# Cross-attention scores in four row tiles at a time, keys projected once per KV head, bias tables laid out per partition, and two buffers for the parts of x

## The chip, the cores and the metric

The kernel runs on the 8 cores of one Trainium2 chip. Every core takes 8 of the 64 sequences (4 groups of 2) and works alone; nothing is exchanged. The metric is the device time of the slowest core, in microseconds (us). The hardware profile that is read below is of core 5, the slowest in the profiled execution.

## The reference

One decoder layer, post-norm, on x of 64 x 128 x 256 (fp32), cut to what is computed:

```python
q, k, v = (einsum('bsd,hpd->bhsp', x, w) + b for w, b in ...)        # 16 heads of 64
attn = softmax(q @ k^T / sqrt(64), axis=2)                           # over the query axis
x = layernorm(x + concat(attn @ v) @ l_w.T + l_b)

q = (x @ Wq) -> 16 heads of 16;  k = ctx @ Wk, v = ctx @ Wv -> 4 KV heads of 16, each shared by 4 query heads
scores = q @ k^T / 4 + w * log1p(|ct_i - ct_j|) + (1 - mask) * -1e9  # ct = cumsum(session_deltas)
x = layernorm(x + (softmax(scores) @ v) @ Wo)

h = square(relu(x @ W_fc.T));  y = h @ W_proj.T                      # 256 -> 1024 -> 256
five spiking steps on y (threshold 1, beta 0.9), mean of the spikes
x = layernorm(x + spikes)
```

## The kernel before

A core goes through 4 groups of 2 sequences (T = 256 tokens). Each of the three stages of a group (self-attention, cross-attention, feed-forward) is cut into 8 pieces of work. One software pipeline runs over all of them: a loop over `n` from 0 to 61 stands on each engine, and `turn(task, n, lag, every)` calls a task in step n if n minus its lag is the number of one of its pieces. Self-attention of group g starts at step 8g, its cross-attention scores at 8g+10, its feed-forward at 8g+21, so that the work of three groups lies side by side in the middle, and only cross-attention and feed-forward are left after step 33. Each engine runs its own list strictly in the order in which the calls stand inside the loop; semaphores tie the engines together. What comes first inside a step is therefore a choice written by hand in these lists (lines 572 to 589 for TensorE, 734 to 757 for ScalarE, 938 to 963 for VectorE, 1017 to 1023 for GpSimd).

PSUM has eight banks: two for scores (`SS`; the first halves hold self-attention scores, the second halves cross-attention scores), and one each for `QK` (projections and almost everything else), `PT` (transposed weights), `HC` (feed-forward hidden in its first half, attention context in its second), `PV`, `Y1`, `Y2`. `use_bank(name, read, count)` makes TensorE wait until the last user of a bank has been read out, and puts down who must have read the new one.

Precision: fp32 operands that matter are split in a high and a low fp32r part, and a product is three matmuls (low x high, high x low, high x high), in `product3` (line 351) and `add_product3` (line 356). Unsplit fp32 matmuls appear in the profile as two instructions each.

Names and lines that the prediction touches:

- SyncE's list of loads (292 to 321): x, weight pieces (256 KB each, in the order of `PIECE_ORDER`), `values_bias_in` (288, the value bias for all partitions out of one 1 KB row with `partition_broadcast`), and the rest.
- `weight_hi`/`weight_lo` (596, 767): the split of a weight piece on ScalarE and VectorE. Pieces 0 to 2 are split ahead of the loop, in order with everything else on these engines.
- `keep_warm` (371): matmuls on constants; 12 ahead of the loop, 8 ahead of the second self-attention scores (407), 8 ahead of each of the last two `x2_transposed`.
- `keys`, `queries`, `scores_x`, `weights_T`, `weighted_values` (458 to 530): cross-attention on TensorE. Here `wk2` holds each KV head's weights four times, so the keys of a group are 2 x 256 columns. `scores_x` handles one of 8 units of a group: two KV heads, each with 32 rows of contraction, 256 columns, three matmuls.
- `maxima_x` (872) on VectorE adds the time bias to a unit's scores and takes row maxima, 4 instructions of 128 x 128; `exponentials_x` (678) on ScalarE; `sums_x` (885); `weights_normed` (1001) on GpSimd; `weights_copy` (685) on ScalarE takes the transposed weights out of `PT`.
- `x_part` (600) and `next_x_rest` (968) write the two parts of the next group's x over those of this one, after its last projection.
- `norm_self` (801): the first layer norm; its result is transposed in `x1_transposed` (476), copied (669), and projected by `queries`.

## Time and profile before

| | |
|---|---|
| time, median of 3 runs (range) | 312.97 us (311.62 to 312.98) |
| the profiled execution's own time | 314.08 us |
| its span on core 5 (first to last instruction) | 311.5 us |
| spans of the 8 cores | 304.8 to 311.5 us |
| TensorE busy / ScalarE / VectorE / GpSimd | 282.6 / 215.6 / 171.5 / 93.6 us |
| share of the chain that ended last: TensorE / VectorE / ScalarE | 73% / 12% / 7% |
| mean granted TensorE clock, core 5 | 0.965 |
| moved by DMA | 13.10 MB, mean 42 GB/s |

The span is what the trace shows; 2.6 us of the execution's time lie around it. The chain follows the last instruction back through whatever released each step. Busy shares are an average over the whole program, and the pipeline's stages differ: about 12 us of start, a long middle in which three groups overlap, and a tail from about 235 us in which ever fewer tasks are left.

### The profile page before, as it was taken

The page shows a single profiled execution, that of the slowest core. Times are in us where ns is not written, and L with a number is a line of the kernel's source. Part 1 is how long each engine was busy: PE and PEld are TensorE (multiplying, and loading weights), DVE is VectorE, ACT ScalarE, POOL GpSimd, SP SyncE. Part 2 cuts the span into 40 slices and gives each one's busy share as a digit, 9 for nine tenths or more (in the row PEclk, how much of TensorE's full clock was granted, in tenths as well). Part 3 has the DMA queues.
Part 4 walks back from the last instruction along what each step waited for, and adds up shares of the span by engine and source line. Part 5 has one row for each costly group of instructions (what it writes and reads, how often), then busy time and mean ns, then how long its engine had stood idle before and what let it go on. Part 6 is the DMA issues. An engine that isn't in the chain of part 4 may idle for free.

```text
span 311.5 us, 6915 instructions; the slowest of 8 cores (304.8 to 311.5 us)
## 1 busy us (share of the span) xinstructions
PE 282.6 (91%) x2360; PEld 243.5 (78%) x2360; DVE 171.5 (55%) x625; ACT 215.6 (69%) x817; POOL 93.6 (30%) x113
## 2 busy tenths in 40 slices
PE   8699999788999999999999999999988988996960
PEld 8698888577887977797888798989866776795950
DVE  2346566764344574463455744734466883765665
ACT  4568787486779866876977777669857758853640
POOL 1023152013225222222553033334340534651430
PEclk9899999997999999999999999999999998998895
DMA  6989621300000020000000100000000000000000
GB/s 114 241 177 335 209 72 49 93 11 2 0 2 1 20 75 29 1 2 0 2 18 3 67 2 2 1 3 0 2 1 2 0 35 2 1 2 34 3 34 34
DMA packets 8962, 13.10 MB, mean 42 GB/s; under 512 B 1888, under 2 KB 3424, under 8 KB 8928
## 3 DMA queue, kind: packets, MB, share of 16 engines
q1 hardware_dynamic: 8928, 12.67, 14.4%
q8 instruction: 19, 0.31, 0.4%
q14 instruction: 15, 0.12, 0.1%
HBM read 11.61 MB, written 1.05 MB: 41 GB/s over the span
## 4 chain that ended last, share of the span: by engine, by line
PE 73%; DVE 12%; ACT 7%; issue 3%; DMA 2%; POOL 1%; SPq 1%; DVEq 0%; ACTq 0%
PE bank_qk L351 18%; PE bank_y L356 13%; PE bank_hc L351 6%; PE bank_scores L415 6%; PE bank_hc L425 5%; PE bank_scores L356 5%; PE bank_pt L509 4%; PE bank_y L351 3%; PE bank_qk L485 3%; DMA pT<-in_weights 2%; ACT p_sb L681 2%; PE bank_pv L526 2%; DVE bn L776 2%; PE bank_pv L535 2%; DVE p_sb L879 2%
## 5 line engine op out<-in xcount | busy, mean ns | idle before, releaser
L979 POOL TENSOR_TENSOR vn<-v_sb,rsum 128x256 f32<-128x256 f32 x32 | 22.7, 710 | 133.9 <-DVE rsum L820 133.9
L681 ACT ACTIVATE p_sb<-p_sb,negmax 128x128 f32<-128x128 f32 x128 | 49.5, 389 | 7.0 <-DVE negmax L879 7.0
L631 ACT ACTIVATE e_sb<-bank_scores,negmax 128x128 f32<-128x128 f32 x128 | 45.4, 372 | 0.7 <-DVE negmax L814 0.5
L879 DVE CUSTOM_DVE_ANT_0 p_sb<-bank_scores,tbias 128x128 f32<-128x128 f32 x128 | 29.5, 287 | 26.5 <-PE bank_scores L356 22.5
L1011 POOL TENSOR_TENSOR h_lo<-h_sb,h_hi 128x256 fp32r<-128x256 f32 x32 | 26.3, 823 | 57.2 <-ACT h_hi L711 21.4
L1003 POOL TENSOR_TENSOR p_sb<-p_sb,rsum 128x512 f32<-128x512 f32 x32 | 33.3, 1039 | 13.8 <-DVE rsum L887 13.8
L814 DVE TENSOR_REDUCE negmax<-bank_scores 128x4 f32<-128x512 f32 x32 | 22.0, 689 | 12.4 <-PE bank_scores L415 12.1
L415 PE MATMUL bank_scores<-q_sb,k_sb 64*128 64x128 f32 x256 | 22.9, 297 | 5.1 <-ACT k_sb L622 3.3
L351 PE MATMUL bank_qk<-x_hi,wqk_lo 128*128 128x256 f32 x112 | 25.5, 309 | 1.6 <-DVE q_lo L869 1.0
L631 ACT ACTIVATION_READ_ACCUMULATOR e_sb<-bank_scores,negmax 128x1 f32 x128 | 26.9, 210 | 0.0
L415 PEld LDWEIGHTS bank_scores<-q_sb,k_sb 64*128 64x128 f32 x256 | 16.9, 186 | 12.0 <-issue 5.9
L706 ACT ACTIVATE relu_sb<-bank_hc 128x256 f32<-128x256 f32 x28 | 10.8, 384 | 19.4 <-PE bank_hc L351 19.1
L681 ACT ACTIVATION_READ_ACCUMULATOR p_sb<-p_sb,negmax 128x1 f32 x128 | 24.1, 188 | 0.0
L351 PE MATMUL bank_qk<-x_hi,wqk_hi 128*128 128x256 f32 x112 | 22.8, 285 | 0.0
L351 PE MATMUL bank_qk<-x_lo,wqk_hi 128*128 128x256 f32 x112 | 22.7, 285 | 0.0
L425 PE MATMUL bank_hc<-e_sb,vn 128*64 128x128 f32 x256 | 21.0, 285 | 0.6 <-ACT relu_sb L706 0.6
L356 PE MATMUL bank_y<-wpj_hi,h_lo 128*128 128x256 f32 x64 | 20.9, 326 | 0.6 <-POOL h_lo L1011 0.5
L834 DVE TENSOR_TENSOR ctx_lo<-bank_hc,ctx_hi 128x256 fp32r<-128x256 f32 x32 | 13.5, 423 | 14.1 <-ACT ctx_hi L638 13.9
L620 ACT ACTIVATE q_sb<-bank_qk,qb_scaled 128x256 f32<-128x256 f32 x28 | 13.5, 482 | 9.8 <-PE bank_qk L351 9.7
L351 PEld LDWEIGHTS bank_qk<-x_hi,wqk_lo 128*128 128x128 f32 x112 | 17.7, 196 | 3.2 <-DVE q_lo L869 1.5
L509 PE MATMUL bank_pt<-ident_sb,p_sb 128*128 128x128 f32 x128 | 20.1, 280 | 0.0
L688 ACT COPY pT<-bank_pt 128x512 f32<-128x512 f32 x32 | 18.8, 589 | 1.7 <-PE bank_pt L509 1.7
(174 smaller groups left out, 775.1 us busy)
## 6 DMA issues: line engine op xcount, KB each, us to landing
pT<-in_weights SPq DMA_DIRECT2D x5, 256.0 KB, 5.4
x_raw<-in_xT SPq DMA_DIRECT2D x4, 256.0 KB, 3.7
c_raw<-in_cT SPq DMA_DIRECT2D x4, 256.0 KB, 2.9
x<-in_weights SPq DMA_DIRECT2D x4, 256.0 KB, 4.6
x_res<-in_x SPq DMA_DIRECT2D x4, 256.0 KB, 2.7
out<-result SPq DMA_DIRECT2D x4, 256.0 KB, 2.0
y_sb<-in_weights SPq DMA_DIRECT2D x3, 256.0 KB, 5.7
vb_sb<-in_v_b SPq DMA_DIRECT2D x4, 128.0 KB, 7.8
```

The costliest lines, as they stand in the source:

```text
L351: last = pe.matmul(dst, w[wp](c), m[mp](c), start=(t == 0), stop=(t == len(terms) - 1))
L356: mm = pe.matmul(dst, w[wp], m[mp], start=first and t == 0, stop=last and t == 2, skip_group_check=True, **tile)
L415: last = pe.matmul(SS[:, hh, tok], k_sb[rows, i % 2, tok], q_sb[rows, i % 2, tok], start=True, stop=True)
L425: last = pe.matmul(HC[rows, T + b * P:T + (b + 1) * P], vn[:, i % 2, b, rows], e_sb[:, i % 2, hh, b, :], start=True, stop=True)
L509: last = pe.transpose(PT[:, h * P:(h + 1) * P], p_sb[:, j % 2, h, :], ident_sb[:, :])
L631: last = act.activation(e_sb[:, i % 2, hh, b, :], SS[:, hh, b * P:(b + 1) * P], ACT.Exp, bias=negmax1[:, i % 2, n:n + 1], accum_out=sums1[ ...
L681: last = act.activation(p_sb[:, j % 2, h, :], p_sb[:, j % 2, h, :], ACT.Exp, scale=-1.0, bias=negmax2[:, j % 2, h:h + 1], accum_out=sums2[ ...
L814: dve.tensor_reduce(negmax1[:, i % 2, :].rearrange("p (h b) -> p h b", h=2), SS[:, :, S1_COLS].rearrange("p h (b q) -> p h b q", b=G), AX. ...
L879: last = dve.tensor_tensor_reduce(p_sb[:, j % 2, h, :], SS[:, h // 2, T + h % 2 * P:T + (h % 2 + 1) * P], tbias[:, g % 2, b, :], -1.0, LAR ...
L979: pool.tensor_tensor(vn[:, i % 2, :, :].rearrange("p b (h d) -> p b h d", h=2), v_sb[:, i // 2 % 2, :, i % 2 * P:(i % 2 + 1) * P].rearrang ...
L1003: pool.tensor_tensor(p_sb[:, j % 2, :, :], p_sb[:, j % 2, :, :], rsum2[:, j % 2, :].unsqueeze(2).to_broadcast([P, REP, P]), ALU.mult)\
L1011: pool.tensor_tensor(h_lo[:, k % H_BUFS, :], h_sb[:, k % H_BUFS, :], h_hi[:, k % H_BUFS, :].bitcast(F32), ALU.subtract).then_inc(h_ready, 1)
```

## The change

- Loads: the value bias, the output bias, the mask and the time-bias weight come from DRAM arrays that already hold a row for each of the 128 partitions, in place of one row read by `partition_broadcast`. The third weight piece is issued ahead of the first value bias, and the small bias `qk_b` after the first piece.
- The third projection (`qk_proj` with i = 2) stands ahead of the scores of step 2; the 8 constant matmuls that stood there are gone.
- x's two parts have two buffers, so `x_part` waits for the projections of the group before the last one only; it and `next_x_rest` move from lag 7 to lag 5.
- Keys: `wk2` holds each KV head twice, the projection gives 128 rows x 256 columns, once; kz_hi and kz_lo are half as wide. The query weights are reordered so that all four KV heads of one half of their query heads lie in one 128-row tile.
- Scores: one call handles a quad, that is two units: four row tiles of 32 rows, one for each KV head, term by term, into `HC`'s first half, `PT`'s first half and the two second halves of `SS`. There are 4 calls per group, in even steps. The maxima of both units follow one another in one step; p, its maxima and sums have four buffers in place of two.
- Queries go to `SS` (second halves) in place of `QK`, and stand later in step 10; `x1_transposed` moves from the end of step 9 to after `context_self` in step 10; `v_proj` moves ahead of `ffn_up`; ScalarE's `weights_copy` moves ahead of `qk_copy`.

```diff
+QUADS = UNITS // 2
+P_BUFS = 4
-        x_hi, x_lo = sb("x_hi", [DC, T], F32R), sb("x_lo", [DC, T], F32R)
+        x_hi, x_lo = sb("x_hi", [2, DC, T], F32R), sb("x_lo", [2, DC, T], F32R)
-        kz_hi, kz_lo = sb("kz_hi", [2, DC, T], F32R), sb("kz_lo", [2, DC, T], F32R)
+        kz_hi, kz_lo = sb("kz_hi", [2, T], F32R), sb("kz_lo", [2, T], F32R)
+        def s2_out(kv):
+            return (HC[:, 0:T], PT[:, 0:T], SS[:, 0, S2_COLS], SS[:, 1, S2_COLS])[kv]
...
-                sp.dma_start(vb_sb[:, u * D:(u + 1) * D], v_b[u * D:(u + 1) * D].partition_broadcast(P))\
-                  .then_inc(vb_loaded[u], 16)
+                sp.dma_start(vb_sb[:, u * D:(u + 1) * D], v_b[u]).then_inc(vb_loaded[u], 16)
...
-                if i == 1:
-                    keep_warm(WARM_GAP)
...
-                for t in range(DC):
-                    for c in range(DC):
-                        last = pe.matmul(QK[:, t * T:(t + 1) * T], wk2_sb[:, c, t * P:(t + 1) * P], c_raw[:, c, :],
-                                         start=(c == 0), stop=(c == DC - 1))
+                for c in range(DC):
+                    last = pe.matmul(QK[:, 0:T], wk2_sb[:, c, :], c_raw[:, c, :], start=(c == 0), stop=(c == DC - 1))
...
-                use_bank("QK", q2_evac, g + 1)
+                use_bank("SS", q2_evac, g + 1)
...
-            def scores_x(j):
-                use_bank("SS", s2_read, j + 1)
-                for kvl in range(2):
-                    rows = slice(kvl * HD + jp * 2 * XD, kvl * HD + (jp + 1) * 2 * XD)
-                    last = add_product3(SS[:, kvl, S2_COLS], [q[rows, t, tok] for q in (q2_hi, q2_lo)],
-                                        [k[rows, :, t, tok] for k in (kz_hi, kz_lo)], True, True,
-                                        tile_position=(rows.start, 0))
+            def scores_x(d):
+                use_bank("HC", s2_read, 2 * d + 1)
+                use_bank("PT", s2_read, 2 * d + 1)
+                use_bank("SS", s2_read, 2 * d + 2)
+                for term, (qp, kp) in enumerate(((q2_lo, kz_hi), (q2_hi, kz_lo), (q2_hi, kz_hi))):
+                    for kv in range(KV):
+                        rows = slice(2 * XD * kv, 2 * XD * (kv + 1))
+                        last = pe.matmul(s2_out(kv), qp[rows, t, tok], kp[rows, :, tok], start=(term == 0),
+                                         stop=(term == 2), skip_group_check=True, tile_position=(rows.start, 0))
+            def scores_x_first(d):
+                if d % QUADS == 0:
+                    scores_x(d)
+            def scores_x_more(d):
+                if d % QUADS:
+                    scores_x(d)
...
             for n in range(ALL_STEPS):
+                turn(qk_proj_early, n, 0)
                 turn(scores_self, n, 1)
-                turn(queries, n, 10, STEPS)
                 turn(context_self, n, 2)
+                turn(x1_transposed, n, 10, STEPS)
                 turn(ffn_down, n, 24)
                 turn(x2_transposed, n, 21, STEPS)
                 turn(heads_out, n, 20, STEPS, 1)
                 turn(weights_T, n, 12)
-                turn(qk_proj, n, 0)
+                turn(qk_proj_more, n, 0)
+                turn(queries, n, 10, STEPS)
                 turn(attn_out, n, 2)
-                turn(scores_x, n, 10)
+                turn(scores_x_more, n, 10, 2)
                 turn(keys, n, 9, STEPS)
                 turn(values_and_times, n, 5, STEPS)
+                turn(v_proj, n, 0, 2)
+                turn(scores_x_first, n, 10, 2)
                 turn(ffn_up, n, 21)
                 turn(heads_out, n, 17, STEPS, 0)
                 turn(weighted_values, n, 13, 2)
-                turn(x1_transposed, n, 9, STEPS)
-                turn(v_proj, n, 0, 2)
...
-                act.wait_ge(qk_mm, past(STEPS * g))
-                act.wait_ge(v_mm, past(VU * g))
+                act.wait_ge(qk_mm, past(STEPS * (g - 1)))
+                act.wait_ge(v_mm, past(VU * (g - 1)))
...
+            def maxima_quad(d):
+                maxima_x(2 * d)
+                maxima_x(2 * d + 1)
```

Where instructions stand, first on TensorE at the start of the program, from the projection of step 1 (into `bank_pt`) to the first context (`bank_hc<-e_sb,vn`). Before:

```order
L351 MATMUL bank_pt<-x_hi,wqk_lo 128x256 x2
L351 MATMUL bank_pt<-x_lo,wqk_hi 128x256 x2
L351 MATMUL bank_pt<-x_hi,wqk_hi 128x256 x2
L375 MATMUL bank_qk<-ones_sb 128x128 x8
L415 MATMUL bank_scores<-q_sb,k_sb 128x128 x4
L425 MATMUL bank_hc<-e_sb,vn 64x128 x4
```

After (the line numbers are those of the changed kernel):

```order
L357 MATMUL bank_pt<-x_hi,wqk_lo 128x256 x2
L357 MATMUL bank_pt<-x_lo,wqk_hi 128x256 x2
L357 MATMUL bank_pt<-x_hi,wqk_hi 128x256 x2
L357 MATMUL bank_qk<-x_hi,wqk_lo 128x256 x2
L357 MATMUL bank_qk<-x_lo,wqk_hi 128x256 x2
L357 MATMUL bank_qk<-x_hi,wqk_hi 128x256 x2
L357 MATMUL bank_qk<-x_hi,wqk_lo 128x256 x2
L357 MATMUL bank_qk<-x_lo,wqk_hi 128x256 x2
L357 MATMUL bank_qk<-x_hi,wqk_hi 128x256 x2
L426 MATMUL bank_scores<-q_sb,k_sb 128x128 x4
L436 MATMUL bank_hc<-e_sb,vn 64x128 x4
```

The eight constant matmuls are gone, and the twelve matmuls of the third projection, which stood after the first context, stand in their place.

Second, on TensorE in the last group's cross-attention (a step from 34 on, in which no projection of self-attention is left): `bank_pt<-ident_sb,p_sb` are the transposes of `weights_T`, the rows with `kz` the scores, `bank_hc<-x2T` is `ffn_up`. Before:

```order
L509 MATMUL bank_pt<-ident_sb,p_sb 128x128 x4
L356 MATMUL bank_scores<-kz_hi,q_lo 128x256
L356 MATMUL bank_scores<-kz_lo,q_hi 128x256
L356 MATMUL bank_scores<-kz_hi,q_hi 128x256
L356 MATMUL bank_scores<-kz_hi,q_lo 128x256
L356 MATMUL bank_scores<-kz_lo,q_hi 128x256
L356 MATMUL bank_scores<-kz_hi,q_hi 128x256
L351 MATMUL bank_hc<-x2T_hi,wfc_lo 128x256 x2
```

After, in an even step (an odd one has no rows with `kz`):

```order
L528 MATMUL bank_pt<-ident_sb,p_sb 128x128 x4
L512 MATMUL bank_hc<-kz_hi,q_lo 128x256
L512 MATMUL bank_pt<-kz_hi,q_lo 128x256
L512 MATMUL bank_scores<-kz_hi,q_lo 128x256 x2
L512 MATMUL bank_hc<-kz_lo,q_hi 128x256
L512 MATMUL bank_pt<-kz_lo,q_hi 128x256
L512 MATMUL bank_scores<-kz_lo,q_hi 128x256 x2
L512 MATMUL bank_hc<-kz_hi,q_hi 128x256
L512 MATMUL bank_pt<-kz_hi,q_hi 128x256
L512 MATMUL bank_scores<-kz_hi,q_hi 128x256 x2
L357 MATMUL bank_hc<-x2T_hi,wfc_lo 128x256 x2
```

The scores now write `bank_pt` right behind the transposes that fill it, and `bank_hc` right ahead of the feed-forward that fills it.

## Rows read from the trace of the kernel before

**Rows 1.** The profile's page: span, and the chain by engine.

```profile
span 311.5 us, 6915 instructions; the slowest of 8 cores (304.8 to 311.5 us)
...
PE 73%; DVE 12%; ACT 7%; issue 3%; DMA 2%; POOL 1%; SPq 1%; DVEq 0%; ACTq 0%
```

**Rows 2.** The chain in order of time, the start (start us, us, what).

```profile
3.05 7.50 DMA pT<-in_weights
...
12.04 0.71 PE bank_scores L415 x8
...
15.14 2.58 PE bank_qk L375 x16
...
18.37 0.59 PE bank_hc L425 x8
...
20.57 0.70 PE bank_y L356 x6
```

**Rows 3.** Windows: us, busy PE, PEld, DVE, ACT, POOL; PEclk, DMA share, GB/s.

```profile
6.00:7.00 1.00, 1.00 (x9) 1.00 (x8) 0.53 (x1) 0.08 (x1) 0.00 (x0) 1.00 0.48 27
...
9.00:10.00 1.00, 0.39 (x4) 0.18 (x2) 0.00 (x0) 0.00 (x0) 0.00 (x0) 1.00 1.06 326
...
14.00:15.00 1.00, 1.00 (x7) 1.00 (x6) 0.09 (x1) 1.00 (x6) 0.00 (x0) 0.50 0.77 213
```

**Rows 4.** Page, groups of ACT (busy us, mean ns | idle before).

```profile
L681 ACT ACTIVATE p_sb<-p_sb,negmax 128x128 f32<-128x128 f32 x128 | 49.5, 389 | 7.0 <-DVE negmax L879 7.0
L631 ACT ACTIVATE e_sb<-bank_scores,negmax 128x128 f32<-128x128 f32 x128 | 45.4, 372 | 0.7 <-DVE negmax L814 0.5
...
L620 ACT ACTIVATE q_sb<-bank_qk,qb_scaled 128x256 f32<-128x256 f32 x28 | 13.5, 482 | 9.8 <-PE bank_qk L351 9.7
```

**Rows 5.** DMA issues by tile: KB each, median us to landing.

```profile
vb_sb<-in_v_b SPq DMA_DIRECT2D x4, 128.0 KB, 7.8
```

**Rows 6.** Timeline of PE around one unit of scores (start us, us, instruction).

```profile
65.60 0.28 PE L356 MATMUL bank_y<-lw_hi,ctx_hi 128*128 128x256 f32 x1
65.81 0.40 PE L356 MATMUL bank_scores<-kz_hi,q_lo 32*128 32x256 f32 x2
...
66.37 0.50 PE L351 MATMUL bank_y<-wv_hi,x_lo 128*128 128x256 f32 x2
```

**Rows 7.** Chain, tiled matmuls of four column tiles (L526).

```profile
222.14 0.57 PE bank_pv L526 x8
```

**Rows 8.** Chain through the first group's layer norm and queries.

```profile
54.80 0.70 DVE x_res L840
...
58.71 0.66 PE bank_y L472 x4
59.37 0.65 PE bank_scores L415 x8
...
60.12 1.98 PE bank_qk L485 x8
...
62.74 0.70 DVE q_lo L869
```

**Rows 9.** Groups by line, PE: busy, mean ns, idle before and releasers.

```profile
L351 PE MATMUL bank_qk<-x_hi,wqk_lo 128*128 128x256 f32 x112 | 25.5, 309 | 1.6 <-DVE q_lo L869 1.0 <-POOL x_lo L972 0.6
L415 PE MATMUL bank_scores<-q_sb,k_sb 64*128 64x128 f32 x256 | 22.9, 297 | 5.1 <-ACT k_sb L622 3.3 <-DVE negmax L879 1.8
...
L485 PE MATMUL bank_qk<-x1T,wq_sb 128*128 128x256 f32 x32 | 7.9, 390 | 0.9 <-ACT x1T L671 0.7
```

**Rows 10.** Chain: maxima of one unit on VectorE, and a value projection.

```profile
98.47 0.29 DVE p_sb L879
...
99.40 0.02 DVE negmax L879
...
104.13 1.63 PE bank_qk L351 x12
```

**Rows 11.** Timeline of ACT in the last group.

```profile
261.38 0.39 ACT L706 ACTIVATE relu_sb<-bank_hc 128x256 f32<-128x256 f32 x1 [0.87 <-PE bank_hc L351]
...
264.13 0.58 ACT L688 COPY pT<-bank_pt 128x512 f32<-128x512 f32 x1
...
268.24 0.39 ACT L706 ACTIVATE relu_sb<-bank_hc 128x256 f32<-128x256 f32 x1 [0.79 <-PE bank_hc L351]
```

**Rows 12.** Windows, as in rows 3, of 4 us.

```profile
74.00:78.00 4.00, 4.00 (x26) 3.83 (x26) 1.36 (x4) 2.51 (x14) 1.20 (x2) 0.59 0.01 4
```

More of the change, by code:

```diff
@@ L938, in _ @@
             for n in range(ALL_STEPS):
-                turn(queries_rest, n, 10, STEPS)
                 turn(context_rest, n, 2)
@@ L954, in _ @@
                 turn(residual_self, n, 9, STEPS)
-                turn(maxima_x, n, 10)
+                turn(queries_rest, n, 10, STEPS)
+                turn(maxima_quad, n, 10, 2)
                 pieces_turn(weight_lo, n, 1, 1)
```

117 lines of the change are left out of this document (63 added, 54 removed).

## The prediction
> **What bounds the kernel now.** I read the chain of waits first, since it says what a saved microsecond is worth: 73% of it is TensorE, 12% VectorE, 7% ScalarE [rows 1]. The middle of the program is TensorE without gaps, so matmul time taken out there is span taken out, as long as nothing else comes late. Then I read the chain in order of time for the places where it leaves TensorE. There are four kinds. The start: a weight piece is under way for 7.5 us, and the first scores begin at 12.04 us [rows 2]. The layer norm ahead of each group's cross-attention, on VectorE [rows 8]. Waits of TensorE for banks: by groups, 1.8 us for cross-attention maxima, 1.0 us for the low part of the queries, 0.6 us for x's low part, 0.7 us for the copy of the transposed x [rows 9]. And the tail, where ScalarE sets a step of 3.4 us ((268.24 - 261.38) / 2) [rows 11]. Last the windows, for the clock and the DMA rate [rows 3, 12].
>
> The sum is made against the profiled execution, 314.1 us (span 311.5 and 2.6 around it). The median of the runs is 1.1 us lower, so a gain is taken off 313.0 at the end.
>
> **Start.** The third piece is issued at 3.05 and lands at 10.55 [rows 2]. Between 6 and 7 us the DMA engines are busy for half the time and move 27 GB/s, and from 9 us on 326 GB/s [rows 3]. The value bias is issued just ahead of the piece, 128 KB out of one 1 KB row; four such loads take a median of 7.8 us to land [rows 5], and 128 KB at 27 GB/s are 4.7 us, as long as the slow stretch. I take the repeated read of one row as the cause. After the change x and three pieces, 1 MB, come first; at 326 GB/s from about 2.3 us on, the third lands near 5.6 us, ahead of its need. So the first scores follow the two first projections, which in the trace end shortly after 9 us (TensorE is busy for 0.39 of the us from 9 on [rows 3]): 9.3, in place of 12.04. From there the path is scores 0.7, maxima 0.7, exponentials 1.4, q and k copies 0.9 (four times 372 ns, which overlap a little with what reads their sums, and twice 482 ns [rows 4]): the second scores at 13.0. In the trace they stand at 17.7, behind a projection at half clock (granted 0.50 [rows 3]) and 2.58 us of constant matmuls [rows 2]. The third projection now fills that gap. The context of step 2 begins at 13.7, its copies take 0.8, and the first output product begins at 15.1 to 15.3, in place of 20.57 [rows 2]: **-5.2 us**. From there TensorE is the bound in both, and the later loads only come earlier. Bounds: 0 if the third piece is as late as now, -6.5 if the waits at 14.3 vanish as well.
>
> **Keys.** 8 instructions become 4. The queries' eight of the same form take 1.98 us [rows 8], so 1.0 us goes per group; ScalarE and VectorE lose half of two copies each, beside other work. In groups 1 to 3 TensorE has enough to do beside the norm, so I count 3 x 1.0. In group 0 the norm itself is the bound: from 54.80 to the transposes at 58.71, 3.9 us [rows 8]. There scores (0.65) and context (0.6) now stand ahead of the transposes and are done in its shade, so 1.25 goes. **-4.25 us.** Bounds -2 to -5.
>
> **Queries.** Moved behind the projection, they free TensorE of the waits for `q_lo` and for the copy of x1T, 1.0 + 0.7 in the groups, and 0.8 more of weight loads behind the same waits [rows 9]: -2.5. But they now take `SS`, whose last user is the self-attention scores of the same step. VectorE is late with these maxima, since they stand behind the norm and the keys; by the durations above the exponentials end 0.8 us after the projection has covered them, in groups 0 and 1: +1.6. **-0.9 us**, bounds -2.5 and +2.
>
> **Two x buffers.** The 0.6 us wait for `x_lo` goes [rows 9], and what is late next is already covered: **-0.6 us**. SyncE issues x one group ahead as before, and the copy two steps earlier finds it landed.
>
> **The quads on TensorE.** One unit takes 0.56 us (65.81 to 66.37), and the step in from full tiles costs 0.1 more (65.60 + 0.12 to 65.81), and about as much the step out, a part of which is in the 0.56 [rows 6]. I take 0.66 a unit, 1.32 for two. A quad is 12 matmuls on four row tiles with one step in. The trace has no 32-row matmuls in turn on four tiles. Bounds: 0.093 us each, as now (0.56 / 6), or full overlap, three times 0.118, the pitch of full matmuls (0.70 / 6 [rows 2]). The nearest row is `weighted_values`, four column tiles in turn: 8 instructions in 0.57 us, 0.071 each, where one alone would need twice that or more [rows 7]. With it a quad is 12 x 0.071 + 0.1 = 0.95, 0.35 less. 4 of the 16 quads lie in the last group, where ScalarE is the bound; 12 x 0.35 = **-4.2 us**, bounds -1.2 (12 x 0.1) and -10.4 (12 x 0.87).
>
> The Trainium skill (TensorEngine Tiling, Theoretical Speedup) gives up to 4x for a contraction of 32 rows and less. By that a quad would be the 0.35 us of the lower bound; the column tiles of this trace do not get so far. The same page (PSUM Bottleneck) warns that tiling makes the matmuls faster and not the reading of PSUM, which may become the bound. That is the weight on the other side here.
>
> **New waits in the middle.** A unit's maxima take 0.95 us (98.47 to 99.42) [rows 10]; those of a quad are two such runs, about 1.85 us with the start. Queued behind a quad on TensorE are next step's self-attention scores, which want `SS`, and behind them everything. In even steps a value projection (1.63 us with the steps between tile forms [rows 10], 12 x 0.118 for its matmuls) now lies between, so about 0.4 us shows, at steps 12, 14, 16 and 20: +1.6. At steps 10 and 18 the quad stands last and nothing covers it: +3.8. At step 26 `ffn_up` wants `HC`, read first: +0.95. From step 22 on feed-forward covers the rest. In odd steps there are no scores, and the 1.8 us now waited for maxima [rows 9] go. **+4.55 us**, bounds +1 and +12.
>
> **The last group.** From step 34 on no projection lies between the transposes and the quad, so the quad waits in `PT` until ScalarE has copied them, and `ffn_up` waits in `HC` for the first maxima. Counted from relu: relu and square 0.8, exponentials 1.55 (four times 389 ns [rows 4]), copy 0.6; in the trace it is 3.33 from relu at 261.38 to the copy's end at 264.71, another copy among it [rows 11]. So the quad starts at 3.0, ends at 3.95, `ffn_up` ends at 5.8; the odd step then takes ScalarE's own 3.0. A pair of steps is 8.9 us, in place of 2 x 3.43 and some 0.4 for the output step, 7.3. Three pairs (36, 38, 40): +4.8. At step 34 the queries stand later and their low part is no longer covered: +0.5. **+5.3 us**, bounds +1 and +8.
>
> **Clock.** The trace has a stretch from 74 to 78 us at a granted 0.59 [rows 12], that is 1.65 of its 4 us of TensorE time lost, shortly after a wait for maxima. The waits move; I take half such a dip off, **-1.0 us**, bounds -2.5 and +2.5.
>
> **Sum.** -5.2 - 4.25 - 0.9 - 0.6 - 4.2 + 4.55 + 5.3 - 1.0 = -6.3: 307.8 for the profiled execution, **306.7 us** for the median. Within the terms' bounds this case alone runs from 303 to 310.5.
>
> **Rivals.**
> 1. *The row tiles overlap fully.* Then the quads give -10.4 in place of -4.2, and the time is 300.5. For it: 64-row tiles already run below their full pitch. Against it: four column tiles reach 0.071 and not less [rows 7]. The skill's 4x (above) is this case.
> 2. *Slower: the banks are given back late.* A quad holds four banks in place of two for two runs of maxima. VectorE takes them up only behind this step's other work, which waits in order for exponentials of ScalarE. If each of the 16 quads keeps TensorE waiting 0.65 us longer than I count, that is +10.4, and the time is 317.1. It decides from 0.4 us per quad on (6.3 / 16). For it: only a value projection stands between, and ScalarE is busy for two thirds of the span. Against it: today TensorE waits only 1.8 us for maxima [rows 9].
> 3. *The third piece lands as late as now*, since what is slow is the first reading from DRAM by all cores and not the repeated row. The -5.2 goes: 311.9. Against it: the rate before and after the slow stretch [rows 3].
> 4. *The row tiles do not run side by side more than now.* The quads give -1.2 and the time is 309.7.
>
> **How the numbers follow.** Forecast 0.50; rival 1 0.17; rival 2 0.11; rival 3 0.09; rival 4 0.13. From no change a measurement tells about 0.5%, 1.6 us. Faster by more than that (below 311.4): forecast, rivals 1 and 4, 0.80. Within it: rival 3 and a little of the others, 0.10. Slower (above 314.5): rival 2, 0.10. The range leaves out half of rival 1's far side and most of rival 2: 299.5 to 312.5.
>
> **What would show it.** Right: the third piece lands before 6 us and the slow stretch is gone; the first output product begins near 15 us; a quad of scores takes about 0.85 us; waits of TensorE for maxima of 1.9 us at steps 10 and 18; in the last group pairs of steps near 8.9 us, with waits for the copy of the transposed weights and for maxima. Wrong: quads of 0.4 us, waits for maxima after every quad, or a start that still waits for DMA. The largest doubt is the sum of the two terms for waits, +9.85, which stands on steps put together by hand.

## The result, and the profile after

The changed kernel is slower: 321.55 us (320.84 to 321.69, 4 runs) against 312.73 us for the kernel before in the same comparison. The ratio is 1.0285, with a 95% interval from 1.0255 to 1.0315. The forecast was 306.7 us with a range to 312.5. Both the sign and the range missed.

The page of the changed kernel, with its span, TensorE's busy row, the granted clock in tenths by slices of 8 us, and the chain by engine:

```profile
span 318.4 us, 6867 instructions; the slowest of 8 cores (315.4 to 318.4 us)
...
PE 272.9 (86%) x2328; PEld 238.2 (75%) x2328; DVE 168.9 (53%) x625; ACT 210.7 (66%) x817; POOL 93.7 (29%) x113
...
PEclk9999999979999998999999999999697899799895
...
PE 54%; ACT 20%; DVE 14%; issue 8%; DMA 2%; SPq 1%; DVEq 0%; ACTq 0%
```

TensorE's share of the chain fell from 73% [rows 1] to 54%, and ScalarE's rose from 7% to 20%. TensorE is busy for less time than before (282.6 us there), and yet the span is 6.9 us longer. So matmul time was saved, and waits took more than its place. The medians are 8.8 us apart, since the profiled execution of before was 1.4 us above its median and that of after 0.7 below.

**Where it went.** Four marks that both programs have cut the span: the start of the self-attention scores of steps 8, 10 and 31, and the first feed-forward relu of the last group. (The mark of step 8 belongs to piece 8 of self-attention, counted from 0; its scores stand in the loop step behind it. Steps of quads and of waits are loop steps.) After less before, read to 0.1 us, they stand at -5.2, -4.7, -4.8 and +6.9 us. The start gained, the 154 us of the middle neither gained nor lost, and the last group lost 11.7. For the two longer stretches the windows give TensorE's busy time as well; idle is the difference:

| stretch | kernel | length | busy | idle |
|---|---|---|---|---|
| middle (steps 10 to 31) | before | 154.6 | 151.6 | 3.0 |
| | after | 154.5 | 144.5 | 10.0 |
| last group (to its first relu) | before | 64.1 | 56.5 | 7.6 |
| | after | 75.8 | 58.2 | 17.6 |

In the middle 7.1 us of TensorE's work became 7.0 us of idle time. In the last group the busy time did not even fall, since the granted clock did. The table takes each kernel's slowest core. Over all eight cores the middle takes 153.0 to 154.6 us before and 153.0 to 154.8 after, the last group 62.5 to 64.1 and 73.9 to 75.7, so both readings hold on every core. The rows of the changed kernel behind it (us, busy PE, PEclk, DMA share, GB/s):

```profile
63.30:217.80 154.50, 144.49 (x1320) 0.98 0.04 12
217.80:293.60 75.80, 58.24 (x434) 0.88 0.02 8
```

**The start** (timeline of PE, then the chain, then windows with all engines):

```profile
9.33 0.71 PE L426 MATMUL bank_scores<-q_sb,k_sb 64*128 64x128 f32 x8
13.54 0.71 PE L426 MATMUL bank_scores<-q_sb,k_sb 64*128 64x128 f32 x8 [0.42 <-ACT k_sb L643]
```

```profile
4.00 6.71 DMA p_sb<-in_weights
...
11.26 1.11 ACT e_sb L652 x6
...
15.78 0.98 PE bank_y L362 x6
```

```profile
6.00:8.00 2.00, 2.00 (x17) 2.00 (x16) 0.69 (x1) 1.09 (x3) 0.00 (x0) 1.00 0.99 248
```

The first scores stand at 9.33 (12.04 before [rows 2]), the second at 13.54, the first output product at 15.78 (20.57 [rows 2]). The stretch at 27 GB/s [rows 3] is gone: 248 GB/s from 6 us on. The third weight piece lands at 7.56 us, in place of 10.55 [rows 2], ahead of its need. The start still waits for a DMA for half a us: the maxima of the first scores end at 10.79, and the exponentials begin at 11.26, behind the split of a later piece that lands at 10.71.

The gain lies on some of the cores. The second scores stand between 14.1 and 18.9 us on the cores of the kernel before, and between 12.9 and 14.2 on those of the changed one. Before, cores 3, 4 and 7 were at 14.1 to 14.5; between 6 and 7 us they moved 145 to 229 GB/s, the other five 27 to 76.

**A quad.** The first one, its maxima, and the scores queued behind it. Timeline of the changed kernel:

```profile
60.56 0.38 PE L512 MATMUL bank_hc<-kz_hi,q_lo 32*128 32x256 f32 x1
60.56 0.38 PE L512 MATMUL bank_pt<-kz_hi,q_lo 32*128 32x256 f32 x1
60.56 0.38 PE L512 MATMUL bank_scores<-kz_hi,q_lo 32*128 32x256 f32 x2
...
60.78 0.27 PE L512 MATMUL bank_hc<-kz_lo,q_hi 32*128 32x256 f32 x1
...
60.90 0.28 PE L512 MATMUL bank_scores<-kz_hi,q_hi 32*128 32x256 f32 x2
61.33 0.29 DVE L900 CUSTOM_DVE_ANT_0 p_sb<-bank_hc,tbias 128x128 f32<-128x128 f32 x1 [1.50 <-PE bank_scores L512]
...
63.03 0.08 DVE L900 DVE_READ_ACCUMULATOR2_ANT negmax<- 128x1 f32 x1
...
63.26 0.71 PE L426 MATMUL bank_scores<-q_sb,k_sb 64*128 64x128 f32 x8 [2.08 <-DVE negmax L900]
```

Four matmuls on four row tiles begin together at 60.56, the next four at 60.78, the last four at 60.90. A second quad, which other matmuls follow at once, goes from 72.31 to the next value projection at 72.87: 0.56 us for 12 matmuls. That is what one unit of 6 took before (65.81 to 66.37, two to a row [rows 6]). Then VectorE needs 61.33 to 63.11 for eight maxima, 1.78 us, and TensorE stands still for 2.08 us, since its next scores want `SS`. All eight cores have this stop, and on all eight the granted clock falls to its lower level at its end or right behind it. On core 2 (windows of PE):

```profile
64.00:66.00 2.00, 2.00 (x15) 0.61 0.03 8
66.00:68.00 2.00, 2.00 (x12) 0.53 0.00 0
```

In the middle of the kernel before only core 5 has such a fall [rows 12].

**Waits of TensorE**, whole execution (engine, bank, line <- releaser: us, times, longest):

```profile
PE bank_hc L357 <- DVE negmax L900: 7.0, 6, 1.5
PE bank_scores L426 <- DVE negmax L900: 5.5, 6, 2.1
PE bank_hc L512 <- issue: 3.1, 3, 1.3
...
PE bank_qk L463 <- ACT k_sb L643: 2.1, 3, 0.8
...
PE bank_qk L475 <- ACT k_sb L643: 1.5, 3, 0.7
PE bank_hc L512 <- ACT pT L709: 1.5, 4, 0.5
PE bank_hc L512 <- DVE q_lo L889: 1.5, 1, 1.5
```

Maxima hold TensorE for 12.5 us, where it was 1.8 [rows 9]. 5.5 of it are waits of self-attention scores, the stop of 2.08 us among them, which lies just ahead of the mark of step 10, and the rest in the middle. The 7.0 are `ffn_up` (L357) waiting for `HC`, all but 1.2 behind the mark of step 31. Others stand ahead of the quad itself (L512): 1.5 us for ScalarE's copy out of `PT`, 1.5 for the low part of the queries, and 3.1 for which the trace names no releaser. Two more wait until ScalarE has copied k (L463, L475).

**The last group** (timeline of PE, rows that waited, then windows of 4 us):

```profile
222.26 0.35 PE L512 MATMUL bank_hc<-kz_hi,q_lo 32*128 32x256 f32 x1 [0.48 <-ACT pT L709]
223.92 0.50 PE L357 MATMUL bank_hc<-x2T_hi,wfc_lo 128*128 128x256 f32 x2 [1.03 <-DVE negmax L900]
225.45 1.12 PE L436 MATMUL bank_hc<-e_sb,vn 128*64 128x128 f32 x8 [0.56 <-ACT relu_sb L727]
...
239.76 0.35 PE L512 MATMUL bank_hc<-kz_hi,q_lo 32*128 32x256 f32 x1 [1.49 <-DVE q_lo L889]
241.52 0.50 PE L357 MATMUL bank_hc<-x2T_hi,wfc_lo 128*128 128x256 f32 x2 [1.12 <-DVE negmax L900]
...
262.38 0.35 PE L512 MATMUL bank_hc<-kz_hi,q_lo 32*128 32x256 f32 x1 [1.06 <-issue]
264.05 0.50 PE L357 MATMUL bank_hc<-x2T_hi,wfc_lo 128*128 128x256 f32 x2 [1.03 <-DVE negmax L900]
267.96 0.64 PE L545 MATMUL bank_pv<-pT,vpad 128*32 128x256 f32 x8 [1.06 <-ACT pT L709]
```

```profile
226.00:230.00 4.00, 4.00 (x22) 0.50 0.00 0
...
242.00:246.00 4.00, 4.00 (x25) 0.58 0.00 0
```

Each even step has the same pair of stops: 0.5 to 1.5 us ahead of the quad, 1.0 to 1.5 behind it. And behind stops the granted clock falls to its lower level, 1.2 GHz (0.50).

### The profile page after: what moved, and what is told of

Same layout as the page of the kernel before. It is cut to its first block, busy times and chain, and to the rows that moved or that the text cites. A ratio compares the mean times of both kernels' runs of the same rounds, so it can differ in the third digit from the quotient of the medians.

```text
span 318.4 us, 6867 instructions; the slowest of 8 cores (315.4 to 318.4 us)
## 1 busy us (share of the span) xinstructions
PE 272.9 (86%) x2328; PEld 238.2 (75%) x2328; DVE 168.9 (53%) x625; ACT 210.7 (66%) x817; POOL 93.7 (29%) x113
## 4 chain that ended last, share of the span: by engine, by line
PE 54%; ACT 20%; DVE 14%; issue 8%; DMA 2%; SPq 1%; DVEq 0%; ACTq 0%
PE bank_qk L357 12%; PE bank_y L362 11%; PE bank_hc L357 6%; ACT e_sb L652 6%; ACT p_sb L702 5%; PE bank_scores L426 4%; PE bank_hc L436 4%; DVE p_sb L900 4%; PE bank_pt L528 3%; PE bank_scores L494 2%; PE bank_y L357 2%; DMA p_sb<-in_weights 2%; PE bank_hc L512 2%; DVE bn L797 2%; ACT relu_sb L727 2%
## 5 line engine op out<-in xcount | busy, mean ns | idle before, releaser
L835 DVE TENSOR_REDUCE negmax<-bank_scores 128x4 f32<-128x512 f32 x32 | 22.0, 687 | 17.7 <-PE bank_scores L426 17.7
L426 PEld LDWEIGHTS bank_scores<-q_sb,k_sb 64*128 64x128 f32 x256 | 16.9, 186 | 14.3 <-issue 9.8
L357 PE MATMUL bank_qk<-x_hi,wqk_lo 128*128 128x256 f32 x112 | 25.8, 313 | 0.1
L357 PE MATMUL bank_qk<-x_hi,wqk_hi 128*128 128x256 f32 x112 | 23.3, 291 | 0.0
L357 PE MATMUL bank_qk<-x_lo,wqk_hi 128*128 128x256 f32 x112 | 23.2, 290 | 0.0
L357 PE MATMUL bank_hc<-x2T_hi,wfc_lo 128*128 128x256 f32 x56 | 13.9, 331 | 9.8 <-DVE negmax L900 7.0
L932 DVE TENSOR_TENSOR h_sb<-relu_sb 128x256 f32<-128x256 f32 x24 | 10.6, 442 | 21.4 <-ACT relu_sb L727 21.3
L362 PE MATMUL bank_y<-lw_hi,ctx_lo 128*128 128x256 f32 x64 | 19.7, 308 | 1.7 <-DVE ctx_lo L855 1.7
L528 PE MATMUL bank_pt<-ident_sb,p_sb 128*128 128x128 f32 x128 | 20.8, 288 | 0.0
L709 ACT COPY pT<-bank_pt 128x512 f32<-128x512 f32 x32 | 18.9, 591 | 2.8 <-PE bank_pt L528 2.7
```

The costliest lines, as they stand in the source:

```text
L357: last = pe.matmul(dst, w[wp](c), m[mp](c), start=(t == 0), stop=(t == len(terms) - 1))
L362: mm = pe.matmul(dst, w[wp], m[mp], start=first and t == 0, stop=last and t == 2, skip_group_check=True, **tile)
L426: last = pe.matmul(SS[:, hh, tok], k_sb[rows, i % 2, tok], q_sb[rows, i % 2, tok], start=True, stop=True)
L528: last = pe.transpose(PT[:, h * P:(h + 1) * P], p_sb[:, j % P_BUFS, h, :], ident_sb[:, :])
L709: act.copy(pT[:, j % 4, :], PT[:, :]).then_inc(pt_evac, 1)
L835: dve.tensor_reduce(negmax1[:, i % 2, :].rearrange("p (h b) -> p h b", h=2), SS[:, :, S1_COLS].rearrange("p h (b q) -> p h b q", b=G), AX. ...
```

## The experiments

Twelve kernels were run. The kernel before took 313.2 to 313.4 us beside them. "Marks" are the four starts named above.

**1. The start alone.** In the kernel before: the layouts, the order of the pieces, the early third projection.

```
-sp.dma_start(vb_sb[...], v_b[u * D:(u + 1) * D].partition_broadcast(P))
+sp.dma_start(vb_sb[...], v_b[u])
-piece(1); qkb; values_bias_in(0); piece(2)
+qkb; piece(1); piece(2); values_bias_in(0)
+turn(qk_proj_early, n, 0)      # ahead of scores_self, at step 2 only
-if i == 1: keep_warm(WARM_GAP)
```

> The kernel before with the changes to its start alone: bias tables laid out per partition, the third weight piece ahead of the first value bias, the third projection ahead of the second scores in place of the 8 constant matmuls. Both theories agree here: the trace of the changed kernel is 4.5 us ahead at every self-attention score from step 2 to step 8, and TensorE sets the pace from there on, so 308.2 us against 312.7 before. If the gain is lost again in the middle without the quads, 311 to 313, and then part of the loss was never theirs.

Measured: 307.78 us, ratio 0.983 [0.9804, 0.9855]. Second scores at 13.8 (17.7 before), step 8's 4.3 us earlier. The middle is 153.1 us long, as on seven cores of the kernel before (154.6 on core 5, with the fall of the clock of [rows 12] in it), and the last group 64.1, as before. So the start is worth 5.3 us of the time by itself, and all that is wrong with the changed kernel lies in the rest.

**2. The layouts alone.** Of experiment 1 only the `partition_broadcast` rows.

> The kernel before with the per-partition layouts of mask and biases alone; order of the weight pieces, place of the third projection and the eight constant matmuls as they were. Theory: what held the third piece was the 1 KB row read by 128 partitions of 8 cores at 27 GB/s ahead of it in the queue, so the layouts alone bring 3.5 to 5.0 us: 308.5 to 309.8. Rival: the order of the pieces and the early projection bring it, and the layouts alone 0 to 1.5 us: 311.8 to 313.3.

Measured: 308.84 us, 0.986 [0.9843, 0.9878]. Second scores at 14.1. About 4.3 of the 5.3 us are the layouts; what the order of pieces and the early projection add is near 1 us, with intervals that touch. The slow stretch is gone here too (us, busy PE, PEld, DVE, ACT, POOL, PEclk, DMA share, GB/s):

```profile
6.00:8.00 2.00, 1.46 (x12) 1.25 (x11) 0.63 (x1) 0.73 (x2) 0.00 (x0) 1.00 1.00 346
```

The same bytes, in per-partition rows, move at 346 GB/s where it was 27 [rows 3]. The third piece lands at 7.5 to 8.7 us over the eight cores, in place of 8.2 to 11.8. The repeated read of one row was the cause.

**3. The changed kernel with pairs in place of quads.** Keys once, re-laid queries, every order of the change; but a unit of two row tiles in `SS` at each step.

```
-turn(scores_x_more, n, 10, 2); turn(maxima_quad, n, 10, 2)
+turn(scores_x_more, n, 10);    turn(maxima_x, n, 10)
-s2_out(kv)                     # HC, PT, SS0, SS1
+SS[:, kvl, S2_COLS]            # two row tiles
```

> The changed kernel with everything but the quads: its keys, queries, orders, two x buffers and start stay, but each step handles one unit of two row tiles, taken term by term in turn, into the two second halves of the score banks alone, and one unit's maxima per step, as before. Theory A (the four banks that a quad holds through two runs of maxima, at the steps that have nothing to cover it): the waits go, the start (-4.5), the keys (-3) and some overlap of two row tiles (0.56 to 0.4 us or so a unit, -3) remain: 300 to 305 us. Theory B (the loss lies in the other moves: the copy of the transposed weights ahead of the q and k copies, queries behind the projection in the score banks): the time stays at 317 to 322.

Measured: 309.93 us, 0.9891 [0.9864, 0.9917]. Neither range held. Without quads 11.6 us come back, but what is left of the change is 2.2 us slower than the start alone. Last group: 62.7 us in place of 75.8. Middle: 157.2 on the slowest core, but with two falls of the clock in it; on the six cores that have none it is 154.0 to 154.1, against 153.0 to 154.8 with quads. So there quads are not the loser against these pairs. Core 0 of the two kernels, pairs and then quads (windows of PE over the middle):

```profile
62.90:217.00 154.10, 147.73 (x1328) 1.00 0.05 12
```

```profile
64.00:217.20 153.20, 143.10 (x1322) 0.99 0.04 12
```

TensorE's busy time is 4.6 us less with quads, and the idle time 10.1 us against 6.4. The stretch holds 21 units there and 10 quads here. With 0.66 us taken off for the odd unit, a quad saves some 0.4 us of busy time, an estimate.

**4. The quad's banks read in the other order.** `SS` for heads 0 and 1, read first, `HC` and `PT` last.

```
-return (HC[:, 0:T], PT[:, 0:T], SS[:, 0, S2_COLS], SS[:, 1, S2_COLS])[kv]
+return (SS[:, 0, S2_COLS], SS[:, 1, S2_COLS], HC[:, 0:T], PT[:, 0:T])[kv]
```

> The changed kernel with the quad's four banks given out the other way round: the first two KV heads go to the score banks and their maxima are read first, the other two to the banks of the hidden layer and of the transposed weights. Theory A: the self-attention scores behind a quad wait one run of maxima (0.85 us) less in the two groups without feed-forward beside them, about 8 quads, some 0.4 to 0.85 each, -4 us; the feed-forward behind a quad in steps 32 to 40 waits one run more, 5 times 0.85, +4 us; so the sum is within 2 us of 321.5, but the gain at step 24 over the changed kernel is 3 us or more and is given back after step 31. Theory B: neither stretch moves by more than 1 us.

Measured: 326.81 us, 1.0428 [1.0396, 1.046]: 5.3 us worse, where a balance within 2 us was expected. The middle gains nothing (155.2), and the last group goes to 81.4. The waits for maxima up to step 31 only change hands: those of the scores shrink from 5.5 to 2.4, those of `ffn_up` grow from 1.2 to 3.0. Which bank is late decides who waits, and that the banks are late is the cost.

**5. Short maxima.** The maxima read 32 of 128 columns; the rest of the cross-attention scores is left out, and the exponentials read old data there, so this kernel does not compute the reference. VectorE's part of a quad takes 1.13 us in place of 1.78.

> The changed kernel with the maxima taken over 32 of 128 columns of each head (the rest of the scores is left out, what the exponentials read there is old data), so that a quad's eight instructions on VectorE take about half as long or less, all waits kept. Theory A: every quad gives its banks back some 0.8 us or more earlier; of 16 quads about 13 have TensorE waiting, -8 us or more, to 313 or below. Theory B: less than 2 us, 320.

Measured: 313.48 us, 1.0013 [0.9985, 1.004], 8.1 us less than the changed kernel. Middle 150.7 (-3.8), last group 71.5 (-4.2). So 0.65 us less of VectorE's time for each quad is worth 8.1 us, while the unit before had hidden that time nearly whole (1.8 us of waits [rows 9]). It is not all: the last group is still 7.4 us above before.

**6. Pairs and every order as before.** Of the change only the start, the keys once, the re-laid queries and the two x buffers stay.

```
-turn(queries, n, 10, STEPS)       # behind attn_out, into SS
+turn(queries, n, 10, STEPS)       # behind scores_self, into QK
-turn(weights_copy, n, 12)         # ScalarE, ahead of qk_copy
+turn(weights_copy, n, 12)         # ScalarE, behind rsqrt_guess
```

> The kernel with units of two row tiles (the one of the run before this with everything but the quads, 309.9 us) and every order put back as it was before the change: queries at the start of their step and in the projection bank, transposes of the normed x at the end of step 9, value projection last, transposed weights copied after q and k. The start, the keys projected once and the two x buffers stay. Theory B1 (the moved orders cost what the kernel with units lost between steps 10 and 31, 157.2 us against 154.6 before and 153.0 with the new start alone): that stretch falls to 150 to 151.5, since the keys also save 1 us in three groups, and the time to 304 to 306. Theory A (order is harmless, it is only the quads' banks): the time stays within 1 us of 309.9.

Measured: 309.53 us, 0.9856 [0.9803, 0.9909], no better than the start alone, although TensorE has less to do. The time is theory A's, but not for its reason, as the trace shows. Windows of PE in this kernel, and the queries in its chain:

```profile
52.00:54.00 2.00, 0.00 (x0) 0.88 0.00 0
54.00:56.00 2.00, 1.80 (x10) 0.50 0.34 93
56.00:58.00 2.00, 2.00 (x10) 0.50 0.93 220
58.00:60.00 2.00, 2.00 (x6) 0.50 0.24 80
```

```profile
56.47 3.73 PE bank_qk L494 x8
```

The keys' shorter product ends sooner, but the norm is what TensorE waits for there, so it only waits longer: 2.48 us, in place of 1.6 before. Behind that the clock is granted at its lower level, and the queries take 3.73 us instead of 1.98 [rows 8]. All eight cores show it (0.50 to 0.80 from 54 to 60 us).

**7. Quads up to step 30, pairs from step 32 on.**

```
+ALONE = 22
-turn(maxima_quad, n, 10, 2)
+turn(maxima_quad, n, 10, 2)       # only units below ALONE
+turn(maxima_alone, n, 10)         # the ten units of steps 32 to 41
```

> The changed kernel with quads up to step 30 and units of two row tiles, one a step, in the score banks alone, from step 32 on (the last pair of the third group and all of the last group). Theory A: the loss of 11.7 us that the changed kernel takes after the scores of step 32, against before, comes from quads with nothing between them and the tasks that want their banks; it goes, and the time is 309 to 311.5. If the late loss were the half clock by itself, or the queries' new place, 316 or more would stay.

Measured: 309.56 us, 0.9861 [0.9805, 0.9917]; 12.0 us less than the changed kernel. The last group takes 64.0 us, as before, with the middle at 153.5. Five quads out of 16 cost the whole loss.

**8. Experiment 3 with ScalarE's copy of the transposed weights back behind the queries' copy.**

> The kernel with units of two row tiles in which one order is put back: ScalarE copies the transposed weights after q and k again. With units nothing on TensorE wants that bank early, and the q and k copies are what the next scores wait for. If this order is the cost of the moves, 2 us or more go of 309.9, to 308 or below; if it is the queries and the transposes, less than 1 us goes.

Measured: 308.35 us, 0.9825 [0.9784, 0.9866], 1.6 us less than experiment 3, with intervals that just touch. Middle 153.9 in place of 157.2 on the slowest cores, which have falls of the clock in it; 152.3 to 152.5 in place of 154.0 to 154.1 on the cores without one. That lies between the two expectations. The early copy delays the copies of q and k: the waits for k in the middle, 1.7 us in experiment 3, are gone here.

**9. The quad's matmuls head by head**, three terms of one row tile after one another, in place of four tiles in turn.

```
-for term, (qp, kp) in enumerate(...):
-    for kv in range(KV):
+for kv in range(KV):
+    for term, (qp, kp) in enumerate(terms):
```

> The changed kernel with the quad's 12 matmuls in another order: all three terms of one KV head, then the next head, as the kernel before wrote its units. The question is why 12 matmuls of a quad take 0.56 us, as long as 6 of a unit before. If what counts is that neighbours in the list lie on different row tiles, this order takes about twice as long, 1.1 us a quad, and the whole is 5 us or more slower than 321.5; if row tiles run side by side in whatever order, the quad stays at 0.56 us and the time within 1.5 us of 321.5.

Measured: 323.11 us (2 runs), 1.0297 [1.0241, 1.0352], 1.6 us above the changed kernel and within the intervals of both. A quad that other matmuls follow at once takes 0.57 us (73.68 to 74.25). The trace still shows the four tiles side by side, although they stand apart in the program:

```profile
61.79 0.38 PE L513 MATMUL bank_hc<-kz_hi,q_lo 32*128 32x256 f32 x1
61.80 0.38 PE L513 MATMUL bank_pt<-kz_hi,q_lo 32*128 32x256 f32 x1
61.81 0.39 PE L513 MATMUL bank_scores<-kz_hi,q_lo 32*128 32x256 f32 x2
```

So the order within a quad is nothing to gain by.

**10. Experiment 6 with TensorE kept busy where the keys' product was shortened.** The same two matmuls once more, into the unused half of the bank.

```
+for c in range(DC):
+    last = pe.matmul(QK[:, T:2 * T], wk2_sb[:, c, :], c_raw[:, c, :], ...)
 last.then_inc(kr_mm, 1)
```

> The old orders with pairs of row tiles, and the keys' group followed by the same two matmuls once more into the unused half of bank_qk, so TensorE works as long there as the kernel before (1.97 us instead of 1.10), while ScalarE and VectorE still split only half as much. Theory: with the old orders TensorE stood idle 2.48 us ahead of the transposes and was granted half its clock for some 6 us; with the filled gap the idle stretch is 1.6 us again, the granted clock stays 1.00 there, the queries take 1.97 us instead of 3.78, and the kernel comes to 307.0 (306.0 to 308.0). Rival: the idle stretch has nothing to do with it, the clock falls there anyway, and the time is 309.5 to 310.4.

Measured: 307.34 us, 0.9803 [0.9784, 0.9822]. More work, 2.2 us less time. The intervals of the two kernels touch; the trace decides it. The same places in this kernel:

```profile
54.00:56.00 2.00, 1.97 (x15) 1.00 0.77 264
56.00:58.00 2.00, 1.19 (x12) 1.00 0.35 129
```

```profile
54.55 2.01 PE bank_qk L496 x8
```

Full clock on seven of the eight cores from 54 to 60 us, and 2.01 us for the queries. In the middle this kernel has TensorE busy for 1.7 us more than experiment 6 and takes 0.4 longer (core 2 of each: 150.0 of 152.9 us, and 148.3 of 152.5). So of what the shorter keys save TensorE there, a quarter is saved of the time. This kernel is the fastest of all that were run, by 0.44 us over the start alone, which is less than the intervals tell apart.

**11. Experiment 7 with the copy of the weights in its old place**, as in 8.

> Quads up to step 30, pairs of row tiles from step 32 on (309.56 before), and ScalarE's copy of the transposed weights back in its old place behind the queries' copy. Theory: the moved copy costs the same 1.6 us here as it did with pairs throughout, and the time is 308.0 (307.2 to 308.6). If quads in the middle gain on top once nothing holds bank_pt longer than needed, it is 306.0 to 307.0. Rival: with quads the early copy is needed, since the second quad waits for bank_pt, and the time goes up to 310.5 or more.

Measured: 315.97 us, 1.0089 [1.007, 1.0107]. The rival held: 6.4 us worse than experiment 7, where the same edit made the pairs 1.6 faster. Waits of TensorE in the middle:

```profile
PE bank_hc L513 <- issue: 5.3, 6, 1.1
PE bank_hc L513 <- ACT pT L730: 2.2, 2, 1.2
```

The quad (L513) now stands 7.5 us behind a copy that leaves `PT` late. For 2.2 of them the trace names the copy (pT). For the 5.3 it names no releaser; in experiment 7 the two were 0.8 and 0.3 us, and the copy's place is all that was changed. The length of the middle for the four combinations, on the slowest core and, behind it, on the shortest of the eight:

| | copy late | copy early |
|---|---|---|
| pairs | 153.9, 152.3 (exp. 8) | 157.2, 154.0 (exp. 3) |
| quads | 162.7, 160.7 (exp. 11) | 153.5, 153.1 (exp. 7) |

The shortest core is the fairer reading: with pairs it has no fall of the clock in the middle, while with quads every core has at least one. Quads in `PT` need the early copy, and the early copy costs the pairs 1.7 us. What quads save on TensorE (4.6 us, experiment 3) they pay for with it, with the maxima and with the clock: 153.1 against 152.3 us.

**12. The idle time of the last group filled.**

```
 def scores_x(d):
+    if d >= 11: keep_warm(4)
     ...
     last.then_inc(s2_mm, 1)
+    if d >= 11: keep_warm(4)
```

> The changed kernel, with four constant 128x128 matmuls on TensorE ahead of each quad and four behind it in steps 32 to 40 (quads 11 to 15), where TensorE stands idle for bank_hc. The waits for the banks stay; only the idle TensorE is kept busy. In the changed kernel the granted clock of the stretch from 218 to 300 us is 0.88 to 0.92, against 0.96 to 0.98 before. Theory: the clock falls behind the idle stretches and costs by itself some 2 to 3 us of the 12 that the last group lost; kept busy, TensorE keeps its full clock (0.98 or more), and the time is 318.0 to 320.0 (321.55 before). Rival: the lost clock lies under the waits for ScalarE and VectorE and costs nothing by itself, so the time is 321 to 323, the added matmuls taking what the clock returns.

Measured: 318.96 us, 1.0158 [1.0085, 1.0231]. The interval is wide, and the reading rests on the stretch: the last group takes 72.8 us in place of 75.8. The granted clock from 218 to 300 us, core 0 and core 2, of the changed kernel and then of this one:

```profile
218.00:300.00 82.00, 62.52 (x484) 0.92 0.02 7
...
218.00:300.00 82.00, 64.37 (x474) 0.88 0.02 7
```

```profile
218.00:300.00 82.00, 70.44 (x573) 0.96 0.02 8
...
218.00:300.00 82.00, 70.09 (x580) 0.98 0.02 8
```

From the mark of step 31 to 287 us no core's clock falls any more, and the last group takes 72.7 to 72.9 us on all eight. In the changed kernel cores 2 and 4 take 75.7, with a mean clock of 0.88 in that stretch, and the other six 73.9 to 74.2, with 0.93. So of the 11.7 us lost in the last group the clock is some 3 on the two slowest cores and 1.1 to 1.4 on the others; it follows from the stops and disappears when they are filled. The rest goes with the quads (experiment 7).

## Why the prediction was wrong

Two terms failed above all: the last group, put at +5.3 us, cost 11.7, and the keys, put at -4.25, gave little over 1 us.

**Start, right in cause, its working too quick.** -5.2 forecast; 4.6 us at the mark of step 7 (45.42 and 40.87), 5.3 of the time in experiment 1. The 5.2 at step 8 hold 0.6 of the x buffers (below). First scores 9.33 (9.3 forecast), second 13.54 (13.0), first output product 15.78 (15.1 to 15.3). The third piece was to land near 5.6 us at 326 GB/s and landed at 7.56, still in time; the half us that the second scores are late is a wait for another piece, which the forecast had left out. It had also taken core 5 for all of them: three cores had no late start to lose. The cause, the repeated row, is shown by experiment 2. Rivals 3 and 4 are out: the third piece no longer sets the start, and four row tiles do run side by side.

**Keys, wrong (-4.25).** The step that failed is "so 1.25 goes" and "so 1.0 us goes per group", taken as a gain of the span. In group 0, from step 8 to 10, the kernel before takes 16.9 us, the one with pairs (experiment 3) 16.5, and the changed one 17.3, with the first quad's stop in it: 0.4 gained in place of 1.25. In the middle 1.7 us less of TensorE's work in two groups are 0.4 us less of time (experiment 6 against 10), and in the last group 0.8 less are 0.4 (shortest cores 62.1 and 62.5). And experiment 10, where TensorE's part of the saving is taken back, is not slower but 2.2 us faster than 6. In group 0 the product stands in the shade of the norm, and made shorter with the old orders it cost the clock. Experiments 8 and 10 against 1 (308.35 and 307.34 against 307.78) bound keys, re-laid queries and x buffers together to about 0.6 us either way.

**Two x buffers, right (-0.6).** From step 7 to 8 every core takes 5.7 us before and in experiments 1 and 2, and 5.1 in every kernel with the two buffers; the wait for `x_lo`, 0.6 us [rows 9], is gone.

**Queries (-0.9), not measured by itself.** Of the waits that were to go, none for `q_lo` is left ahead of the last group, and 0.2 for x1T. The new wait, for exponentials, is 0.9 us, where +1.6 was forecast. But the last group's first quad waits 1.49 for `q_lo`; with pairs in place of quads it is the same 1.49 (experiment 3), so it belongs to the queries' later place.

**Quads on TensorE, right in kind, mis-sized.** 0.95 us forecast for a quad with the step in, 0.65 measured (0.56 and 0.09 for the step in, 72.10 + 0.12 to 72.31); 0.35 saved forecast, some 0.4 by the busy time (experiment 3), 0.67 by the timeline (1.32 - 0.65). The error was to price row tiles by the column tiles of [rows 7]. Those are unsplit fp32 matmuls, and eight of them without tiles take 1.98 us [rows 8], 0.25 each and not 0.118: their 0.57 us are 3.5 times less, so that row showed four tiles side by side and was no argument against rival 1. The row that had the answer was quoted: [rows 6] shows the first two matmuls of a unit as x2 with one start. A unit was already three rounds of two, and a quad is three rounds of four. The Trainium skill (TensorEngine Tiling, Theoretical Speedup) gives up to 4x for 32 rows; the trace agrees in kind, with twice the matmuls in the same 0.56 us, which is 2.5 times as fast as 12 full matmuls at a pitch of 0.118 us would be (an estimate, 1.42 us). So rival 1's mechanism happened, though a quad took 0.56 us and not 0.35. Its time did not, since this was worth nothing on the path.

**New waits in the middle (+4.55), half of them seen.** The maxima were forecast well: 1.9 us at steps 10 and 18 (2.08 and 2.06 measured), 0.4 at steps 12, 14, 16 and 20 (0.34 to 0.35), 0.95 at step 26 (1.22), and in sum 5.5 + 1.2 against 1.8 before, +4.9. Missed was the other side: ScalarE's copy of the weights, which the change moves ahead of the copies of q and k. Waits for k come to 3.3 us in the middle (2.1 + 1.2), and for `PT` ahead of the quad to 1.0. The prediction did not price this move at all. With the larger saving on TensorE, 7.1 less and 7.0 more make nothing.

**The last group (+5.3), too small by more than half: 11.7.** This is the largest miss of the sum, and the term was mis-sized for three reasons. The price of a pair of steps was near: 9.3 us (268.3 to 277.6) for 8.9. But the count began at step 34, while the self-attention projections end with step 31, so steps 32 and 33 are bare too: 0.48 + 1.03 + 0.56 us of stops, and the last group's queries begin 18.4 us behind the mark of step 31, in place of 15.2 before. The low part of the queries is waited for 1.49 us, not 0.5. And the clock, next.

**Clock (-1.0), wrong sign.** A single dip in the trace of before was read as a stroke of bad luck that would half go. In the middle it was on one core of eight; with quads every core has one or two, behind the stops of 2.1 us at steps 10 and 18. From 218 to 300 us the granted clock went from 0.96 to 0.98 on the cores before down to 0.88 to 0.92. Experiment 12 puts the last group's part at +3.0 us on the slowest core.

**Rival 2** had the sign and the mechanism (banks that come back late), with 0.11, and at 317.1 us it came nearest. Its place was wrong: it spread 0.65 us over 16 quads, while the loss lies in the last five, where no projection stands between. The argument held against it, that TensorE waits only 1.8 us for maxima today, was no argument: two banks were given back under cover of TensorE's work, and the change both doubled the banks and took work away from the cover. The Trainium skill (TensorEngine Tiling, PSUM Bottleneck) says that tiling speeds up TensorE and not the evacuation of PSUM. The trace agrees: a quad takes 0.56 us to write and 1.78 us to read.

What stays open: what the queries' move to `SS` is worth by itself, and whether quads could gain with banks of their own, which eight banks don't leave room for.

## What to carry to other kernels

A matmul that gets faster by filling more banks at once must be priced by how long those banks are then away from everybody else, and by what stands between the write and their next user at each stage; the tail, where cover runs out, needs a count of its own from the first bare step. Where projections cover the reading, quads came out within 1 us of pairs; where they don't, they lost 12 us. And a gain on an engine that then waits for something else is no gain, and may cost its clock: before shortening work in the shade of a wait, read how long the wait is.

## What the hardware showed

- Matmuls on different row tiles begin together whatever their order in the program: 6 on two tiles and 12 on four tiles both take 0.56 us, term by term or head by head (experiment 9).
- While one 1 KB row was read for 128 partitions by eight cores, five cores moved 27 to 76 GB/s and the other three 145 to 229 (6 to 7 us); with the same bytes laid out by partition all eight moved 242 to 324 (experiment 2), worth 4.3 us of the time.
- A stop of TensorE of 2.48 us was followed by a fall of the granted clock on all eight cores, by six us at 0.50 on the profiled one; the same stop of 1.6 us was followed by one on one core of eight (experiments 6 and 10). Falls also come on single cores: in experiment 10 a wait of 1.12 us at 67 us is followed by a fall to 0.50 on one core of eight. The slowest core, which is the time, is often the one with most such falls.
